# The weighted pass of a graph layer: gathers by slots in runs of sixteen, sums of a block kept in PSUM

### What is the reference?

```python
x = x + L0_gnn(layernorm(x), edges, ...)          # attention over the same edges
x = x + L0_ffn(layernorm(x), ...)                 # eight experts, top two
x = x + L1_gnn(layernorm(x), src, dst, edge_weight, ...)
x = x + L1_ffn(layernorm(x), ...)

def L1_gnn(embeddings, edge_src, edge_dst, edge_val, W1, b1, W2, b2):
    ego = embeddings @ W1.T + b1
    messages = edge_val[:, None] * embeddings[edge_src]
    neighbor = segment_sum(messages, edge_dst, num_segments=6250)
    side = (neighbor + neighbor * embeddings) @ W2.T + b2
    out = leaky_relu(ego + side)
    return out / max(norm(out), EPS)
```

### What does the change do?

The weighted pass becomes a function of its own. It gathers by slots (1664 instead of 1616; a tile of two blocks is gathered twice, by the plan's own indices), so slot and ring place coincide. GpSimd issues sixteen gathers in a row and then waits for all sixteen to land; before run j it waits for the products of run j - 2. TensorE adds products in PSUM, with no start or stop, into the bank (block modulo 8) of the slot's block; ScalarE clears a bank by copying zeros to it, and when a block is complete copies its sums to `acc` and clears the bank for the block eight further on. SyncE passes on, for each group of slots, that the bank it needs is cleared. VectorE only makes the matrices S. The programs of TensorE and VectorE are written out without a loop. The scatters of the sort are issued two before each of the last 65 runs instead of one after each of the last 130 groups. The tables shrink to one row (`BankTables`), the plan stores each block's first slot for them, and GpSimd's iota for the old tables falls away. The attention pass loses only its branches for the weighted case.

```diff
 NTE = NS - (NB - 1)
-TG = NTE // GRP
-AHEAD = 3
...
+            then(v.tensor_copy(STARTI[:, :], START[:, :]))
...
+RUN = 2 * GRP
+RUNS = NS // RUN
+BANKS8 = 8
+class BankTables:
+    BLOCK_AT, START_AT = NS, NS + SG
+    def __init__(self, sh, layer, tag, planned_block, planned_start):
+        self.sh, self.src = sh, (planned_block, planned_start)
+        self.TAB = layer.sb(f"{tag}_TAB", [1, NS + SG + NB - 1], I32)
+        self.s = {n: sh.sem(f"{tag}_{n}") for n in ("loaded", "op")}
+    def banks(self, k):
+        return self.TAB[0:1, k * GRP:(k + 1) * GRP]
+    def cleared(self, k):
+        return self.TAB[0:1, bass.ds(k + self.BLOCK_AT, 1)]
+    def complete(self, b):
+        return self.TAB[0:1, bass.ds(b + self.START_AT, 1)]
     def on_sync(self, sp):
+        block, start = self.src
+        sp.dma_start(self.TAB[:, 0:NS], block).then_inc(self.s["loaded"], 16)
+        sp.dma_start(self.TAB[:, self.START_AT:], start.rearrange("p a -> a p")[:, 1:NB]).then_inc(self.s["loaded"], 16)
     def on_vector(self, v):
         then = Chain(v, self.s["op"])
+        v.wait_ge(self.s["loaded"], 2 * 16)
+        then(v.tensor_scalar(self.TAB[:, self.BLOCK_AT:self.START_AT], self.TAB[:, GRP - 1:NS:GRP], 1.0, None, ALU.add))
+        then(v.tensor_scalar(self.TAB[:, 0:NS], self.TAB[:, 0:NS], BANKS8 - 1, None, ALU.bitwise_and))
+        start = self.TAB[:, self.START_AT:]
+        then(v.tensor_scalar(start, start, float(GRP - 1), None, ALU.add))
+        then(v.tensor_scalar(start, start, 3, None, ALU.logical_shift_right))
...
-            def step_placing(g):
-                r = g % RINGS
-                at_least(pool, s["room"], g - AHEAD + 1)
-                for u in range(GRP):
-                    pool.indirect_dma_start(G[:, r, u, :], None, table, bass.IndirectOffsetOnAxis(
-                        ap=IDX[:, g * GRP + u:g * GRP + u + 1].bitcast(U32), axis=0)).then_inc(gather_done[r], 16)
-                    if u == HG - 1:
-                        pool.wait_ge(gather_done[r], (g // RINGS + rounds0) * 16 * GRP + 16 * HG)
-                if g >= TG - place:
-                    sort.place(pool, 1)
...
-            def onehot(rnd, r, u):
-                k = rnd * RINGS + r
-                rel = REL[:, bass.ds(k * GRP + u, 1)]
-                if u == 0:
-                    at_least(v, s["sum"], (k - RINGS + 1) * 2)
-                v.tensor_scalar(S[:, r, u, :], sh.iota[:, :], rel, WT[:, bass.ds(k * GRP + u, 1)],
-                                ALU.is_equal, ALU.mult).then_inc(s["onehot"], 1)
...
-            def add_of_half(rnd, r, u, blk):
-                k = rnd * RINGS + r
-                if u % HG == 0:
-                    v.wait_ge(s["sum"], k * 2 + u // HG + 1)
-                at_least(v, s["added"], k * GRP + u)
-                v.tensor_tensor(node_sums(blk), pM[r % 2 * 2 + u // HG][:, u % HG, :], node_sums(blk),
-                                ALU.add).then_inc(s["added"], 1)
...
-            def step_weighted(rnd, r):
-                blk = load_registers(v, regs, BLK, (rnd * RINGS + r) * GRP)
-                for u in range(GRP):
-                    if not last(rnd, r):
-                        onehot(*after(rnd, r), u)
-                    add_of_half(rnd, r, u, blk[u])
...
-        if not attend:
-            @block.scalar
-            def _(a):
-                with a.Fori(0, SG) as k:
-                    landed = [a.value_load(tables.landed(k, j), min_val=1, max_val=2 * SG * 16 * GRP) for j in range(RINGS)]
-                    for done, count in zip(gather_done, landed):
-                        a.wait_ge(done, count)
-                    a.sem_inc(s["tiles"], 1)
...
-            def step_weighted(rnd, r):
-                k = rnd * RINGS + r
-                at = places(k)
-                pe.wait_ge(s["tiles"], k + 1)
-                pe.wait_ge(s["onehot"], (k + 1) * GRP)
-                for half in range(2):
-                    at_least(pe, s["added"], (k - 2) * GRP + (half + 1) * HG)
-                    for u in range(half * HG, (half + 1) * HG):
-                        rows = G[:, :, :, :].rearrange("p r u d -> p (r u) d")[:, bass.ds(at[u], 1), :]
-                        m = pe.matmul(pM[r % 2 * 2 + half][:, u % HG, :], S[:, r, u, :], rows.rearrange("p a d -> p (a d)"),
-                                      start=True, stop=True)
-                    m.then_inc(s["sum"], 1)
...
+def weighted_pass(sh, tag, planned, table, acc, acc_zeroed, gather_done, rounds0, tables, sort, place, tail):
+    nc = sh.nc
+    s = {n: sh.sem(f"{tag}_{n}") for n in ("loaded", "onehot", "sum", "bank_free", "cleared", "copied")}
+    with Scope(nc) as sc:
+        IDX = sc.sb(f"{tag}_IDX", [P, NS], I32)
+        REL = sc.sb(f"{tag}_REL", [P, NS])
+        WT = sc.sb(f"{tag}_WT", [P, NS])
+        G = sc.sb(f"{tag}_G", [P, RINGS, GRP, D])
+        S = sc.sb(f"{tag}_S", [P, RINGS, GRP, P])
+        pB = sc.ps(f"{tag}_pB", [P, BANKS8, 512])
+        block = sc.block()
+        n_loads = 3 * 16
+        def gathered(eng, k):
+            eng.wait_ge(gather_done[k % RINGS], (k // RINGS + rounds0 + 1) * 16 * GRP)
+        @block.sync
+        def _(sp):
+            for out, rows in zip((IDX, REL, WT), planned):
+                sp.dma_start(out[:, :], rows).then_inc(s["loaded"], 16)
+            with sp.Fori(0, SG) as k:
+                cleared = sp.value_load(tables.cleared(k), min_val=1, max_val=NB)
+                sp.wait_ge(s["cleared"], cleared)
+                sp.sem_inc(s["bank_free"], 1)
+        @block.gpsimd
+        def _(pool):
+            pool.wait_ge(s["loaded"], n_loads)
+            for j in range(RUNS):
+                at_least(pool, s["sum"], 2 * (j - 1))
+                if 2 * j >= SG - place:
+                    sort.place(pool, 2)
+                for k in (2 * j, 2 * j + 1):
+                    for u in range(GRP):
+                        t = k * GRP + u
+                        pool.indirect_dma_start(G[:, k % RINGS, u, :], None, table, bass.IndirectOffsetOnAxis(
+                            ap=IDX[:, t:t + 1].bitcast(U32), axis=0)).then_inc(gather_done[k % RINGS], 16)
+                gathered(pool, 2 * j)
+                gathered(pool, 2 * j + 1)
+            sort.place(pool, tail)
+        @block.vector
+        def _(v):
+            v.wait_ge(s["loaded"], n_loads)
+            for k in range(SG):
+                at_least(v, s["sum"], k - RINGS + 1)
+                for u in range(GRP):
+                    j = k * GRP + u
+                    m = v.tensor_scalar(S[:, k % RINGS, u, :], sh.iota[:, :], REL[:, j:j + 1], WT[:, j:j + 1],
+                                        ALU.is_equal, ALU.mult)
+                m.then_inc(s["onehot"], 1)
+        @block.scalar
+        def _(a):
+            a.wait_ge(*acc_zeroed)
+            zero = acc[:, NB - 1, :]
+            def clear(bank):
+                a.activation(pB[:, bank, 0:D], zero, ACT.Copy).then_inc(s["cleared"], 1)
+            def take(b, bank):
+                a.activation(acc[:, bass.ds(b, 1), :].rearrange("p a d -> p (a d)"), pB[:, bank, 0:D],
+                             ACT.Copy).then_inc(s["copied"], 1)
+            for bank in range(BANKS8):
+                clear(bank)
+            def emptied(b, bank):
+                groups = a.value_load(tables.complete(b), min_val=1, max_val=SG)
+                a.wait_ge(s["sum"], groups)
+                take(b, bank)
+            with a.Fori(0, NB // BANKS8 - 1) as it:
+                for bank in range(BANKS8):
+                    emptied(it * BANKS8 + bank, bank)
+                    a.wait_ge(s["copied"], it * BANKS8 + bank + 1)
+                    clear(bank)
+            for b in range(NB // BANKS8 * BANKS8 - BANKS8, NB):
+                if b < NB - 1:
+                    emptied(b, b % BANKS8)
+                else:
+                    a.wait_ge(s["sum"], SG)
+                    take(b, b % BANKS8)
+                if b + BANKS8 < NB:
+                    a.wait_ge(s["copied"], b + 1)
+                    clear(b % BANKS8)
+            a.wait_ge(s["copied"], NB)
+        @block.tensor
+        def _(pe):
+            regs = [[pe.alloc_register(f"{tag}_bank{j}_{u}") for u in range(GRP)] for j in range(2)]
+            pe.wait_ge(s["loaded"], n_loads)
+            for k in range(SG):
+                pe.reg_load(regs[k % 2], tables.banks(k))
+                bank = [pe.snap(x, min_val=0, max_val=BANKS8 - 1) for x in regs[k % 2]]
+                pe.wait_ge(s["bank_free"], k + 1)
+                pe.wait_ge(s["onehot"], k + 1)
+                gathered(pe, k)
+                for u in range(GRP):
+                    sums = pB[:, bass.ds(bank[u], 1), 0:D].rearrange("p a d -> p (a d)")
+                    m = pe.matmul(sums, S[:, k % RINGS, u, :], G[:, k % RINGS, u, :], start=False, stop=False,
+                                  skip_group_check=True)
+                m.then_inc(s["sum"], 1)
...
```

(131 more changed lines are left out.)

137 lines of the change are left out of this document (6 added, 131 removed).

### Where does the old version spend its time?

How to read it: one execution, slowest core, us unless ns; L and a number is a source line. 1 busy time by engine, 2 the same in 40 slices (tenths; PEclk the granted TensorE clock), 3 DMA queues, 4 the chain that set the end, 5 groups by cost and what they waited for, 6 DMA issues and landing times. The chain is left out here.

```text
span 8875.7 us, 116142 instructions
## 1 busy us (share of the span) xinstructions
PE 5717.7 (64%) x27644; PEld 4846.1 (55%) x27645; DVE 3952.2 (45%) x10109; ACT 1567.2 (18%) x3440; POOL 5462.1 (62%) x5690
## 2 busy tenths in 40 slices
PE   3777777777772688881454544444445588899894
PEld 2556555555551577771333333333334488888883
DVE  4566666777776500004344434343434522222225
ACT  0122222222220233330000000000000233333331
POOL 2666666666666566666666666666666566666662
PEclk7777888878886599996677767677767678888875
DMA  3333333333332344443333322222221122223345
GB/s 108 90 89 90 89 89 87 90 87 90 89 90 72 100 143 144 144 145 108 96 89 89 88 80 80 80 80 80 81 80 49 36 67 65 66 65 68 65 65 163
DMA packets 426059, 793.32 MB, mean 89 GB/s; under 512 B 129163, under 2 KB 267135, under 8 KB 425685
## 3 DMA queue, kind: packets, MB, share of 16 engines
q0 software_dynamic: 235504, 474.87, 22.0%
q1 hardware_dynamic: 190436, 317.20, 10.7%
HBM read 720.67 MB, written 70.98 MB: 89 GB/s over the span
## 5 line engine op out<-in xcount | busy, mean ns | idle before, releaser
L1153 PE MATMUL g_pM<-g_G,g_S 128*128 x3328 | 1217.3, 544 | 1529.7 <-ACTq L1047 1184.6
L833 POOL DMA_INDIRECT g_G<-table,X x1664 | 1580.5, 950 | 915.9 <-issue 438.1
L843 POOL DMA_INDIRECT g_G<-table,g_IDX x1616 | 1540.5, 953 | 867.0 <-issue 481.7
L1153 PEld LDWEIGHTS g_pM<-g_G,g_S 128*128 128x128 f32 x3328 | 931.6, 287 | 1815.3 <-issue 1612.1
L1121 PE MATMUL g_pM<-g_G,g_S 128*128 128x260 f32 x3328 | 1252.6, 536 | 680.7 <-DVE acc L950 648.6
L1696 POOL DMA_INDIRECT q_G<-table,slot x1072 | 1040.5, 971 | 609.6 <-issue 288.3
L1121 PEld LDWEIGHTS g_pM<-g_G,g_S 128*128 128x128 f32 x3328 | 813.0, 263 | 975.6 <-DVE acc L950 747.9
L618 POOL DMA_INDIRECT slots<-sort_PAIR,sort_ADDR x1024 | 1028.8, 1005 | 446.3 <-issue 293.9
L958 DVE TENSOR_TENSOR acc<-g_pM,acc 128x256 f32 x1664 | 695.6, 418 | 1347.7 <-PE g_pM L1153 656.0
L950 DVE TENSOR_TENSOR acc<-g_pM,acc 128x260 f32 x1664 | 711.8, 428 | 258.0 <-PE g_pM L1121 86.7
L938 DVE TENSOR_SCALAR g_S<-iota,g_REL,g_WT 128x128 f32<-128x128 f32 x1664 | 590.0, 355 | 193.8 <-issue 171.8
(11 more groups left out here) (334 smaller groups left out, 6876.5 us busy)
## 6 DMA issues: line engine op xcount, KB each, us to landing
e_W<-in_L_ffn_W SPq DMA_DIRECT2D x210, 512.0 KB
sort_PAIR<-slot_rows SPq DMA_DIRECT2D x66, 512.0 KB
g_G<-table,X POOLq DMA_INDIRECT x1664
g_G<-table,g_IDX POOLq DMA_INDIRECT x1616
ys_all<-ew_Y SPq DMA_DIRECT2D x196, 128.0 KB
sm_Y<-ys_all SPq DMA_DIRECT2D x28, 896.0 KB, 11.0
q_ST<-slot_rows SPq DMA_DIRECT2D x34, 512.0 KB
sort_ADDR<-slot_rows SPq DMA_DIRECT2D x34, 512.0 KB
```

The costliest lines, as they stand in the source:

```text
L833: pool.indirect_dma_start(G[:, r, u, :], None, table, bass.IndirectOffsetOnAxis(ap=IDX[:, k * GRP + u:k * GRP + u + 1].bitcast(U32), axis= ...
L843: pool.indirect_dma_start(G[:, r, u, :], None, table, bass.IndirectOffsetOnAxis(ap=IDX[:, g * GRP + u:g * GRP + u + 1].bitcast(U32), axis= ...
L1153: m = pe.matmul(pM[r % 2 * 2 + half][:, u % HG, :], S[:, r, u, :], rows.rearrange("p a d -> p (a d)"), start=True, stop=True)
```

### What were the times without the change?

| what | value |
|---|---|
| median of 3 executions | 8871.41 us (8861.91 to 8873.13) |
| the profiled execution | 8877.42 us, its span 8875.7 us |
| mean granted TensorE clock | 0.771 |
| gathers of the weighted pass, first to last start | 4226.5 to 6780.0 us |
| busy in 5000 to 5800 us (800 us): TensorE, VectorE, ScalarE, GpSimd | 369.64, 320.70, 0.00, 525.76 us |
| share of the DMA engines in the same 800 us, granted clock | 0.28, 0.70 |

### What happened to the run time?

The kernel needs nearly the same time, 0.42% more.

| | kernel before | changed kernel |
|---|---|---|
| median of 8 executions | 8873.29 us | 8908.47 us (8898.09 to 8921.43) |
| ratio | | 1.0042, 95% interval 1.0031 to 1.0053 |
| span of the profiled execution | 8875.7 us | 8891.8 us |
| first gather of the pass to the end of the last | 2554.5 us | 2569.8 us |

The change made the kernel 0.42% slower. In the profiled pair the pass begins 9.8 us later (4226.5 and 4236.3 us), it is 15.3 us longer, and part of that is given back behind it. The medians differ by 35 us, this pair by 16; where the other 19 us lie the two traces can't tell.

What follows compares the result with a forecast made beforehand. GpSimd's issue of gathers was taken to bound the weighted pass. Removing 356 us of waits and adding 187 and 60 us gave net -109, the tail perhaps 3: 8871 - 112, about 8760 us, 8 times in 10 within 8715 to 8800.

Steps and rivals of the forecast that it cites:

- The pass is bound by GpSimd's issue of gathers.: Weighted pass: each gather holds GpSimd 0.949 us, about 0.30 us before the next; all other engines have slack.
- 202 landing waits removed, 356 us.: Weighted pass: a landing wait in every group of eight gathers goes, about 1.76 us each; 202 cost 356 us.
- 48 more gathers, 60 us.: Weighted pass: 1,664 gathers instead of 1,616, at 1.25 us each, add 60 us.
- 104 landing waits of 1.8 us, 187 us.: Weighted pass: one landing wait added in every run of sixteen gathers, 104 times about 1.8 us, 187 us.
- The ring is two runs deep, and I expect no wait there.: Weighted pass: a run's rows are used up while the next is fetched, so no wait is expected.
- The tail gives perhaps 3 us.: End of the weighted pass: VectorE's last adds fall away, giving perhaps 3 us.
- The slower side named: Weighted pass: eight one-hots in one VectorE run hold up GpSimd's issue, about 9230 us; slower by over 0.2%: chance 0.06.
- landings get slower: Weighted pass, smaller risk: landing time grows with sixteen gathers in flight; at twice the wait 8947 us; no chance of its own.

Runs made afterwards that it cites:

- a gate for each group: Changed kernel with each group waiting for the one group whose ring place it takes, and one landing wait ending a run; 1.0013 of the kernel before, pass 2549.0 us.

### Why was the prediction wrong?

The prediction was 8760 us, 112 us faster than before; measured were 35 us slower, on the wrong side and outside the range. The main cause: with sixteen gathers issued without a pause, TensorE's increments for finished products reach the other engines late (6.35 us in the median, up to 31), GpSimd's gate on those products becomes a wait on the path, and the pass stays at 2548 to 2570 us however the gates and waits were placed. The change's pass took 2569.8 us; the same kernel with its gate in the middle of a run and one landing wait took 2548.1, the best of them; with a 2 us pause after every eighth gather the increments came 0.04 us after the products and every wait was as forecast, but the 104 pauses cost 210 us.

Point by point ("boundary" is the time from the end of a run's sixteenth gather to the start of the next gather; 38 boundaries have no scatters in them, 65 have two):

- "The pass is bound by GpSimd's issue of gathers." Right as far as it goes: taking 594 us of work from VectorE gained nothing, and halving TensorE's products left the kernel at 0.9999 of before. But the issue is bound by waits too, and one was not foreseen.
- "202 landing waits removed, 356 us." Right: the 202 gaps after a group's fourth gather in the pass before hold 354 us beyond the 0.30 us that always passes.
- "48 more gathers, 60 us." Right: 0.95 us busy each and 0.30 us behind it.
- "104 landing waits of 1.8 us, 187 us." This term failed; the boundaries measured 306 us (38 x 2.78 + 65 x 3.08, beyond the 0.30 us and the scatters). Of them 185 are the landing itself (38 x 1.79 + 65 x 1.80 in the kernel with its gate in the middle of a run and one landing wait, where TensorE too starts 2.07 us after a run's last gather). 52 us are the place of the wait: two landing waits put the last landing on an instruction of its own, and with one of them taken away boundaries fell from 2.58 to 2.09 us. 70 us are late increments at boundaries (38 x (3.09 - 2.58) + 65 x (5.97 - 5.19), against the kernel that has its gate in the middle of a run and both landing waits). Another 9 us are small gaps inside runs.
- "The ring is two runs deep, and I expect no wait there." This is the step that failed in kind: the prediction put this wait at nothing. GpSimd's gate wants a group that ends 17 us before the run's last gather does; its increment came up to 20 us late in the trace, and 35 of the 103 boundaries were slow. Taking the gate out of the boundary did not free the time: 55 us of the 70 came back in mid-run, and with each group waiting only for the group whose ring place it takes, 104 us of such waits were left. The pass before showed no such wait, and GpSimd there pauses for a landing in every group of eight: 68% of the increment events that its trace holds come within 0.1 us of the newest product with an increment, and 90% within 1.7 us.
- "The tail gives perhaps 3 us." From the last gather's end to the next stage's first load is 19.7 us before and 17.9 after: 2 us.
- The slower side named, one-hots in one run holding up the gathers, did not happen (a gather took 0.946 us, median), nor did landings get slower (2.06 us with sixteen in flight).
- The stage before the pass was not looked at: it took 173.4 us before, 182.5 in the changed kernel and 180.8 to 191.2 in the ten changed kernels. In all ten VectorE's memset of 10.5 us holds GpSimd's second gather for 12.4 us. That this costs the 9 us is not shown: 4 of them lie behind the stage's last store, and with the same block in all ten kernels the stage's length still differs by 10 us.

What holds the increments back stays open. Shown is what it is not: not the written-out program (looped, 1.0016 and still late), not open accumulation (start and stop on each product, 1.0013 in one execution, still late), not TensorE's own wait for landings (passed on by SyncE, 1.0035 and still late), not the number of products (half of them, 13.7 us late at the median, of which 9.0 are not VectorE's own work). And what ends it: a pause of 2 us in GpSimd's stream after eight gathers, with or without a landing behind it, in one execution each; a shorter pause was not tried. The stream need not stop for an increment to arrive, though: of the changed kernel's 131 starts of VectorE that waited for a late increment, 69 fall between or into gathers that follow one another without a break. And it may be more than increments that falls behind. In the kernel with a gate for each group TensorE's instructions start 0.70 or 1.40 us apart while a group of products drags on, and in the kernel before, in the stage ahead of the pass, VectorE starts operations 1.40 us apart beside a stream of gathers. The profile before thus had a sign of it, outside the pass; that both have one cause is not shown.

The Trainium skill, page "TensorE: Matmul & The Clock Gate", section "The cost: per-tile semaphore tail", says for small matmuls packed into sixteen tiles of the array that a single increment on the last one is safe, and measured its tail as 126 ns. The products here are not packed. The runs with a pause are no slower than that (0.04 us), the runs of sixteen are (6.35 us), and there the measurement decides.

### What carries over to other kernels?

A wait that is taken off the engine that sets the pace may be what lets the others report in time: when the pace rises, look again at every gate, and ask for the time from a producer's end to its consumer's wake, not only whether the work is done by then. Of several waits ahead of an instruction, the one that ends last should stand on the instruction itself; here that was worth 0.5 us each time. And when a wait is moved, count all waits of the engine again: here 55 us came back of 70 that had left one place, and 50 of 52 that had left another.

### What did the runs show of the hardware?

- With sixteen gathers of 128 rows issued without a pause TensorE's semaphore increments come up to 36 us late, and TensorE stands still inside a group of products (up to 19.7 us instead of 6), with 0.70 or 1.40 us from one of its instructions to the next between 5088 and 5100 us; with a pause of 2 us after eight gathers neither happens. Landings (2.06 us) and VectorE's own increments (0.01 us behind its matrices in the trace's events) are not late.
- Beside gathers issued without a pause VectorE too can start its operations 1.40 us apart instead of 0.40: eight times in the stage ahead of the pass in the kernel before, eight times in the changed one.
- The trace holds 3.0 semaphore events a us in the changed kernel's pass and 6.6 and 7.1 in the two with pauses, though the gathers raise as many; where increments are late, events are also missing. Whether recording has a part in it the traces can't say; the timed executions follow the profiled passes (a gate for each group: 1.0013 where the pass is 5.5 us shorter than before and the stage ahead of it 8 us longer).
- The same memset beside the same gather blocks it fully in ten kernels and not at all in the one before. The Trainium skill, page "SBUF — State Buffer", section "Who interferes with whom", says of VectorE in a two-port mode that whichever of it and GpSimd issues first keeps the shared ports for its whole instruction and the other fully blocks. No run here shows in which mode the memset ran. The full block is in the trace (12.42 us for a memset of 10.51), the order is not: the gather had started 0.63 us earlier in both.
